# Second attention's values placed by transfers of head halves into a cleared block, and warming products at three places

### What is the reference?

```python
q = split_heads(x @ Wq + bq)
k = split_heads(x @ Wk + bk)
v = split_heads(x @ Wv + bv)
q = apply_rope(q, cos, sin)
k = apply_rope(k, cos, sin)
att = jnp.einsum('bhqd,bhkd->bhqk', q, k) * (1.0 / math.sqrt(HS))
att = jnp.where(causal[None, None, :, :], att, jnp.float32(-10000000000.0))
att = jax.nn.softmax(att, axis=-1)
y = jnp.einsum('bhqk,bhkd->bhqd', att, v)
y = y.transpose(0, 2, 1, 3).reshape(Bx, Tx, Cx)
return y @ Wp + bp
```

### What does the change do?

Before the attention, GpSimd clears all three buffers of `vm7` once. The transfers then write only the 16 columns of each head that belong to their partitions: for each half j and image i one transfer of 37 rows with 8 pieces of 16 numbers (64 bytes), six for a tile, where there were four. GpSimd's mask and its function are gone, and `pv7` waits for the transfers. Warming products are added ahead of the probabilities' transposes of the first attention for tiles 0, 1, 2, 9 and 10 (3 each), ahead of the last scores of the second attention (5), and behind its last projection (18 instead of 4).

```diff
--- before.py
+++ after.py
@@ -462,9 +462,13 @@
                 if t >= 3:
                     sp.wait_ge(s["pv7"], t - 2)
                 sp.wait_ge(s_vst[t % 2], 2 * 16 * (t // 2 + 1))
+                if t == 0:
+                    sp.wait_ge(s["vm7"], 1)
                 for j in range(2):
-                    split(vm7[j * S:(j + 1) * S, t % 3, :].rearrange("p (i d) -> p i d", i=IM),
-                          v_hbm[t * R:(t + 1) * R, :].rearrange("(i k) d -> k i d", i=IM), S, s_vrep[t % 3])
+                    half = vm7[j * S:(j + 1) * S, t % 3, :].rearrange("p (i n j d) -> p i n j d", i=IM, j=2, d=HD)
+                    made = v_hbm[t * R:(t + 1) * R, :].rearrange("(i k) (n j d) -> k i n j d", i=IM, j=2, d=HD)
+                    for i in range(IM):
+                        load(half[:, i, :, j, :], made[:, i, :, j, :], s_vrep[t % 3])
 
             for t in range(T):
                 n = R if t < T - 1 else R_LAST
@@ -493,14 +497,6 @@
             def ln_scale(layer):
                 return lambda t: rsqrt(t, f"ln_stats{layer}", N_LNA, f"ln_scale{layer}", N_LNR[layer],
                                        shift=layer in ACT_NORMS)
-
-            def pairs_apart(dst, src, name, rows_n, n, sem_name):
-
-                g.tensor_tensor(dst.rearrange("p (n j d) -> p n j d", j=2, d=HD),
-                                src.rearrange("p (n j d) -> p n j d", j=2, d=HD),
-                                C(name, rows_n).unsqueeze(1).unsqueeze(3).broadcast_to([rows_n, n, 2, HD]),
-                                ALU.mult).then_inc(s[sem_name], 1)
-
 
             g.memset(mhalf[:], -0.5).then_inc(s["pool_set"], 1)
             g.memset(ones[:], 1.0).then_inc(s["pool_set"], 1)
@@ -574,6 +570,8 @@
             def clear(n):
                 pool.wait_ge(s["kv"], T)
                 g.memset(qTm[:], 0.0).then_inc(s["qz"], 1)
+                pool.wait_ge(s["quant"], 8)
+                g.memset(vm7, 0.0).then_inc(s["vm7"], 1)
 
 
             def rope_sum(t):
@@ -581,10 +579,6 @@
                 g.tensor_tensor(rot[:, t % 2, 0, :], rot[:, t % 2, 0, :], rot[:, t % 2, 1, :],
                                 ALU.add).then_inc(s["rope_sum"], 1)
 
-
-            def vm7_(t):
-                pool.wait_ge(s_vrep[t % 3], 2 * 16 * 2 * (t // 3 + 1))
-                pairs_apart(vm7[:, t % 3, :], vm7[:, t % 3, :], "pair1", 2 * S, IM * PAIRS, "vm7")
 
             def pn7(t):
                 pool.wait_ge(s["sum7"], N_SUM * (t + 1))
@@ -596,7 +590,7 @@
                   (lambda t: rsqrt(t, "z", N_Z, "rs2", N_RS2), 2), (ln_scale(0), AT_CHOICE), (bf16_parts, 13, 1),
                   (pn0, AT_ATT0 + 4), (low_, 14, 8), (ln_scale(1), AT_FFN - 1),
                   (lambda t: add_row(t, BO, "xn0", "hb0"), AT_ATT0 + 3), (clear, AT_QKV, 1),
-                  (augment, AT_FFN + 1, 2), (vm7_, AT_ATT1 + 3), (ln_scale(3), AT_ROUTE), (ln_scale(2), AT_QKV - 1),
+                  (augment, AT_FFN + 1, 2), (ln_scale(3), AT_ROUTE), (ln_scale(2), AT_QKV - 1),
                   (lambda t: add_row(t, BP, "xn2", "hb2"), AT_QKV + 3))
 
 
@@ -1337,14 +1331,16 @@
                                      other_b[:].unsqueeze(1).broadcast_to([R, HC, KK]), start=False, stop=True)
                 last.then_inc(s["S0"], 1)
 
-            def pT_(t, pr, w, bank, on, free, name, before):
-
-                pe.wait_ge(s[on], t + 1)
+            def pT_(t, pr, w, bank, on, free, name, before, warm=()):
+
                 if t == 0:
                     for done, n in before:
                         pe.wait_ge(s[done], n)
                 if t >= 1:
                     pe.wait_ge(s[free], t)
+                if t in warm:
+                    keep_warm(3, bank)
+                pe.wait_ge(s[on], t + 1)
                 for p in range(PAIRS):
                     o = (p % 4) * RP
                     last = m_.transpose(ps[0:w, bank + p // 4, o:o + R], pr[:, t % 3, p * w:(p + 1) * w], ident[0:R, 0:R])
@@ -1469,6 +1465,9 @@
                 if t == 0:
                     pe.wait_ge(s["xlo"], T)
                     pe.wait_ge(s["ra"], T + 1)
+                if t == T - 1:
+                    pe.wait_ge(s["rank9"], N_READ9)
+                    keep_warm(5, 4)
                 if t >= 1:
                     pe.wait_ge(s["smx7"], 2 * t)
                 for m in range(DC):
@@ -1484,7 +1483,7 @@
 
             def pv7(t):
                 pe.wait_ge(s["PT7"], t + 1)
-                pe.wait_ge(s["vm7"], t + 1)
+                pe.wait_ge(s_vrep[t % 3], 16 * 2 * IM * (t // 3 + 1))
                 pe.wait_ge(s["xT6"], passed(AT_ATT1 + 5 + t, AT_QKV + 1))
                 if t >= 1:
                     pe.wait_ge(s["oT7"], t)
@@ -1527,12 +1526,12 @@
                   (lambda t: w1(t, 1, "rb", "w1b"), AT_FFN + 3, T + 1),
                   (only(w2, 0), AT_FFN + 5), (only(w2, 1), AT_FFN + 4), (pj, 1), (gamps, 13, 1), (between, 12, 3), (G, AT_CHOICE + 4),
                   (imp, AT_CHOICE + 3), (gx, AT_CHOICE + 5), (T2, AT_CHOICE + 1),
-                  (lambda t: pT_(t, pr0, 2 * KK, 4, "pn0", "PT0", "pt0", (("xT2", T), ("hid", T))), AT_ATT0 + 4),
+                  (lambda t: pT_(t, pr0, 2 * KK, 4, "pn0", "PT0", "pt0", (("xT2", T), ("hid", T)), (0, 1, 2, 9, 10)), AT_ATT0 + 4),
                   (pv0, AT_ATT0 + 5), (S0, AT_ATT0 + 2), (hidp, AT_CHOICE + 2), (q_, AT_ATT0), (kv_, AT_ATT0),
                   (lambda t: project(t, oT0, wo0, ps[0:R, 7, 0:D], "oT0", "h4", "op0", "xs", T), AT_ATT0 + 6),
                   (drain, AT_ATT1 + T + 1, 2),
                   (lambda t: pT_(t, pr7, 2 * S, 2, "pn7", "PT7", "pt7", (("rb", T + 1), ("h5", T))), AT_ATT1 + 3),
-                  (pv7, AT_ATT1 + 4), (tq, AT_QKV + 3), (lambda n: keep_warm((4, 0, 6)[n]), AT_ROUTE + T, 3),
+                  (pv7, AT_ATT1 + 4), (tq, AT_QKV + 3), (lambda n: keep_warm((18, 0, 6)[n]), AT_ROUTE + T, 3),
                   (whole(gathers), AT_ROUTE + 4), (whole(G9), AT_ROUTE + 2),
                   (qkv, AT_QKV + 2))
 
```

### What does the profiler show before the change?

How to read it: one execution, slowest core, us unless ns; L and a number is a source line. 1 busy time by engine, 2 the same in 40 slices (tenths; PEclk the granted TensorE clock), 3 DMA queues, 4 the chain that set the end, 5 groups by cost and what they waited for, 6 DMA issues and landing times.

```text
span 336.8 us, 7475 instructions
## 1 busy us (share of the span) xinstructions
PE 307.7 (91%) x2685; PEld 250.1 (74%) x2685; DVE 235.7 (70%) x640; ACT 156.2 (46%) x421; POOL 175.9 (52%) x285
## 2 busy tenths in 40 slices
PE   8998998999898997989999999999999979868985
PEld 8786887878686776879989566667777767747864
DVE  2979699688738687847775546756656697887930
ACT  3235775432423544835555354565666663440230
POOL 0498867573834337614463444686766657620021
PEclk9999999999769999999999999999999989998999
DMA  7999600100000200000000011101111121091010
GB/s 224 266 315 275 158 3 2 44 2 0 0 2 0 99 30 0 3 2 1 3 0 2 14 43 56 42 24 38 38 42 43 43 55 29 15 287 33 27 38 23
DMA packets 16985, 19.53 MB, mean 58 GB/s; under 512 B 4457, under 2 KB 14151, under 8 KB 16950
## 3 DMA queue, kind: packets, MB, share of 16 engines
q1 hardware_dynamic: 16854, 18.87, 19.9%
q0 software_dynamic: 96, 0.20, 0.2%
HBM read 16.48 MB, written 2.56 MB: 57 GB/s over the span
## 4 chain that ended last, share of the span: by engine, by line
PE 56%; DVE 20%; POOL 10%; issue 5%; ACT 3%; DMA 3%; SPq 1%; DVEq 0%; POOLq 0%; ACTq 0%
PE ps L1450 6%; PE ps L1421 5%; PE ps L1478 5%; PE ps L1378 4%; PE ps L1350 4%; PE ps L1407 3%; PE ps L1496 3%; PE ps L1453 3%; POOL rs L489 3%; PE ps L1173 3%; DMA cst<-in_consts 3%; PE ps L1302 2%; PE ps L1519 2%; PE ps L1319 2%; PE ps L1333 2%
## 5 line engine op out<-in xcount | busy, mean ns | idle before, releaser
L488 POOL TENSOR_SCALAR rs<-mv 111x1 f32<-111x1 f32 x66 | 17.7, 268 | 76.3 <-DVE mv L627 62.0
L489 POOL TENSOR_TENSOR rs<-rs,mhalf 111x1 f32<-111x1 f32 x66 | 39.9, 604 | 5.5
L1231 PE MATMUL ps<-folded,arena_a 128*111 128x256 f32 x132 | 30.3, 379 | 0.0
L803 DVE TENSOR_TENSOR arena_a<-ps,cst 111x512 f32<-111x512 f32 x11 | 7.6, 691 | 28.5 <-PE ps L1453 28.5
L558 POOL TENSOR_TENSOR h<-h,row 111x256 f32<-111x256 f32 x33 | 26.5, 805 | 0.0
L581 POOL TENSOR_TENSOR arena_a<-arena_a 111x512 f32<-111x512 f32 x11 | 13.9, 1266 | 23.6 <-DVE arena_a L806 23.6
L1231 PEld LDWEIGHTS ps<-folded,arena_a 128*111 128x111 f32 x132 | 22.3, 176 | 4.4
L774 DVE TENSOR_TENSOR h<-ps,h 111x256 f32<-111x256 f32 x33 | 13.7, 416 | 15.9 <-PE ps L1378 8.1
L1407 PE MATMUL ps<-xhi,w1q 128*128 128x224 f32 (+1 forms) x96 | 22.8, 284 | 2.2 <-ACT hhi L1096 1.7
L1179 PE MATMUL ps<-ones 128*128 128x128 f32 x156 | 23.1, 309 | 1.0 <-POOL ones L506 1.0
L1179 PEld LDWEIGHTS ps<-ones 128*128 128x128 f32 x156 | 22.4, 223 | 1.6 <-POOL ones L506 1.0
(11 more groups left out here) (239 smaller groups left out, 836.7 us busy)
## 6 DMA issues: line engine op xcount, KB each, us to landing
arena_a<-in_patches SPq DMA_DIRECT2D x10, 336.0 KB, 9.8
wide<-v_hbm SPq DMA_DIRECT2D x22, 96.0 KB
v_hbm<-v SPq DMA_DIRECT2D x11, 96.0 KB, 1.7
wide<-in_W1T SPq DMA_DIRECT2D x1, 1024.0 KB, 12.3
wide<-in_W2T SPq DMA_DIRECT2D x1, 1024.0 KB, 16.5
wide<-in_w1f SPq DMA_DIRECT2D x1, 1024.0 KB, 5.9
wide<-in_w2f SPq DMA_DIRECT2D x1, 1024.0 KB, 8.4
out<-h SPq DMA_DIRECT2D x10, 96.0 KB
```

Source lines behind the costliest of these rows:

```text
L488: l(g.tensor_scalar(rs[:, t, 0:1], mv[:, t, 1:2], LN_EPS, None, ALU.add))
L489: l(g.tensor_tensor(rs[:, t, 1:2], rs[:, t, 0:1], mhalf[0:R, :], ALU.pow), shift)
L1231: last = m_.matmul(ps[0:R, 2 + t % 2, 0:D], pT[:, t % 2, c, 0:R], gW[:, c, :], start=(c == 0), stop=(c == PC - 1))
```

### How long did it take before?

| | before |
|---|---|
| time, median of 3 runs | 336.55 us (336.29 to 340.08) |
| time of the profiled execution | 338.59 us |
| its span | 336.8 us, mean granted clock 0.975 |
| TensorE busy | 307.7 us (91%) |
| VectorE busy | 235.7 us (70%) |
| GpSimd busy | 175.9 us (52%) |
| ScalarE busy | 156.2 us (46%) |
| chain that ended last | PE 56%, DVE 20%, POOL 10%, issue 5%, ACT 3%, DMA 3% |
| DMA packets | 16985, of them 4457 under 512 B |

### Faster or slower?

Change in run time: +21.3%.

The changed kernel takes 409.87 us (407.56 to 410.64, four runs) against 336.75 us in the same job. The ratio is 1.2134, with a 95% interval of 1.2042 to 1.2226: 73 us slower. The forecast was 387 us, with 345 to 408 us as its range, and the time lies 2 us above that. The profiled execution of before took 338.6 us, 2 us above its median, and that of the changed kernel 409.6 us.

A forecast was written before the change was run, and what follows sets the result against it. TensorE paced the second attention; the change would make the values' transfers bind, the last landing near 352 instead of 294.4 us: plus 58, minus 3.5, 391 us, leaning to cheaper pieces 387 us, 8 in 10 between 345 and 408 us.

The forecast's parts named there:

- That the stage would turn from TensorE to the transfers: Second attention: a tile's values take 14.2 us on about one busy engine against 8.6 us of TensorE, so plus 58 us.
- The price of a piece: Values' transfers: 64 bytes cost an estimated 8 ns, between 6.5 ns at 4 bytes and 10.7 ns at 148; 1776 pieces a tile.
- The stores in the same queue: Values' transfers of the second attention: eleven tiles of 14.2 us make 156 us from 196.5 us; stores were given no price.
- its leaning: Price of a 64-byte piece: in the cheaper half, as 64 bytes are nearer to 4; 387 us instead of 391 us.
- 3.5 us back from the first clock drop: 88 to 98 us, TensorE full at half speed: warming products cost about 2 us in places without a gap, 3.5 us back.
- The warming's worth: Three stretches at 1.2 GHz: 3.5 us back from 88 to 98 us, nothing sure from 276 to 279 and 303 to 306.
- pieces spread over more engines: Values' transfers: eight or more engines, 2 us a tile, all hidden, both late clock drops go too: 331 us; faster 0.17.
- What the masking gave back: Second attention: the masking that goes took 1.55 us of GpSimd per tile, off TensorE's path.

### Why was the prediction right in its direction and mechanism, and too low?

The main cause is that the change moved a tile's values in transfers of 37 rows that one DMA engine drains alone, in 1776 pieces of 64 bytes. A tile took 15.2 us of SyncE's queue, where the value products before had followed each other at 8.6 us in the first tiles and at 2.8 to 5.4 us at the end. With the same pieces in transfers of 32 and 5 rows, and nothing else changed, the kernel took 350.4 us instead of 409.9: 15.0 us above the kernel before, instead of 73.1.

- **That the stage would turn from TensorE to the transfers: right.** The forecast read from mask and position loads of 37 rows that such a transfer keeps about one engine busy, and priced pieces by their spacing. In the changed kernel 43 pieces came in 0.3 us. The Trainium skill, "DMA: Bandwidth & Descriptors", section "Why a DMA increments its semaphore by 16 and not by 1", says that a transfer runs on the largest number of engines, up to 16, that divides the slowest dimension of both sides, and gives 127 partitions as an example of one engine; 37 has no such divisor but 1. By that rule the trace agrees: 9.9% of sixteen engines. With whole rows of 1 KB in 37-row transfers the kernel before took 356.2 us, so it is the 37 rows, not only the small pieces.
- **The price of a piece: right, in part by luck.** The forecast had 8 ns a piece and 14.2 us a tile, and its 387 us stand for 13.8 us. The pieces of a tile took 13.9 us. Inside a transfer the pieces are only 7.0 ns apart; about twelve pauses of 0.1 to 0.2 us in each tile, which the forecast did not have, make up the rest.
- **The stores in the same queue, the step that failed.** The forecast took a tile for its loads alone and put the store of the next tile, issued in the same queue, at nothing. With it a tile took 15.2 us: SyncE stood in the store's issue for 2.3 us, until the crowded engine had nearly drained the sixth load, so the next tile's loads were issued too late to follow without a gap, and the engine moved no piece for 1.2 to 1.5 us. Between the last two tiles no store was issued, there was no gap, and the value products followed each other at 13.9 us instead of 15.2. There were nine gaps, 11.7 us together. The first piece moved at 197.9 us; eleven times 13.9 us and 11.7 us on top make 362.5 us, where the last piece did move, against 352 us in the forecast's sum and 348 us by its leaning. Whoever prices a stage by its queue has to price all that is in the queue.
- **3.5 us back from the first clock drop: did not arrive.** The clock was held at 1.00 in 84 to 100 us, and the chain ran 4.8 us ahead of the profiled execution of before at 97 us. But the new 2.0 us clear on GpSimd held a VectorE cast for 2.80 us instead of 0.84, over which the lead fell from 3.7 to 1.8 us, and a drop to a clock of 0.66 in 190 to 195 us took the rest: the transfers began at 196.4 us against 196.5. The clear was in the diff, and the forecast gave it no price. That a GpSimd instruction and a VectorE cast can exclude each other for a whole instruction is what the Trainium skill says in "SBUF — State Buffer", section "Who interferes with whom", and the cast, which ends 0.24 us after the clear, agrees. Without the clear the cast took 0.84 us again, while the drop at 190 us stayed; its cause is open.
- **The warming's worth was read from one execution.** With the warming products alone the kernel before took 335.6 us against 335.4 (ratio 0.9998, 0.9946 to 1.0050), though one execution with them spanned 331.6 us. The profiled execution of before had a clock of 0.975 and 338.6 us against a median of 336.6. With no warming, and the values' loads unsplit, another execution kept 1.00 in 84 to 100 us and reached the same point of the chain at 97.5 us, as early as the changed kernel. The clock drop of one trace was taken for the usual state.
- **What is left of the 23 us.** The gaps at the stores are 11.7 us of them and the gain that did not arrive 3.5. The last value products and all behind them took 2.5 us longer than before, the first of them at half the clock. The medians lie 2 us further apart than the two profiled executions. The last 3 us are small: 1.5 us from the first load's issue to its first piece, which the forecast left out, 1 us as 13.9 us are more than 13.8, and rounding.
- **The rival: pieces spread over more engines, all hidden, 331 us.** Refuted twice. They were not spread, and where an experiment spread them, the kernel still took 350.4 us: a tile's twelve issues of 0.7 us and the stores fill 9.3 us. That held up nobody until the ninth tile (286.1 us against 286.2 before), but the last two tiles' 24 issues took 17 us, and the last products began at 302.0 us instead of 293.6. With four such issues for a tile instead of twelve the kernel took 338.2 us, and with twelve issues of whole rows 335.6 us. So half heads cost twice: at the engine that moves them and at the engine that issues them.
- **What the masking gave back: not to be seen.** GpSimd's mask of 1.55 us a tile went, as forecast off the path. With the values of one image only, all else as changed and the transfers cut into 32 and 5 rows, the kernel was 3.3 us slower than before (ratio 1.0104, 1.0022 to 1.0185), not faster. The mask's own worth was not measured apart.

### What carries over to other kernels?

Before a compute step is replaced by a transfer, count the pieces that its pattern makes, and see how many engines the rows divide among; a row count such as 37 gives one engine, and then every later transfer of the queue waits as well. Cutting off a multiple of 16 rows brought 58 us here, and most of the rest came back with fewer issues of such pieces for a tile, not with more engines. And read a clock drop from more than one execution before a fix for it enters a sum.

### What did the runs show of the hardware that was not expected?

- The length of an issue on SyncE depends on what was issued before it: a load of 296 pieces on one engine took 0.61 us to issue as the first of its tile and 2.2 to 2.3 us behind another such load, and a plain store behind it 2.25 us instead of 0.32. Behind a 37-row load of 111 KB the two stores took 5.25 us instead of 0.79.
- Without that wait an issue took 0.32 us for whole rows, and for half heads 0.58 us with 32 rows (256 pieces) and 0.75 us with 5 rows (40 pieces): longer with fewer pieces.
- One engine took 7.0 ns for a piece of 64 bytes (7.8 to 7.9 ns with the pauses in between) and 44 ns for one of 1 KB.
- A GpSimd clear of 74x2304 numbers took 2.0 us and stretched a VectorE cast from 0.84 to 2.80 us. The 0.84 us were already stretched by another clear: alone the cast took 0.39 us.
